# Latent attention in blocks of four query tiles, with the values stationary and the probabilities split and moving

**Profiler page.** One profiled execution on the slowest core, in us unless ns is written; L12 is line 12 of the kernel. 1 busy time (PEld: TensorE's weight loads), 2 busy tenths in 40 slices (PEclk: granted clock), 3 DMA queues, 4 the chain that ended last, 5 costly groups with the idle time before them and its releaser, 6 DMA issues.

```text
span 785.5 us, 16270 instructions
## 1 busy us (share of the span) xinstructions
PE 730.9 (93%) x5670; PEld 642.7 (82%) x5670; DVE 488.0 (62%) x966; ACT 373.6 (48%) x733; POOL 274.1 (35%) x294
## 2 busy tenths in 40 slices
PE   3969995999999979997899999999999999989898
PEld 3658884789999867785799999999999999989787
DVE  3575765698787624787566555555666666546663
ACT  4336552656666134257545554545454545422440
POOL 5256624344342305475222222222222222301410
PEclk9879999999999989999799999999999999999999
DMA  4024001940000000003000000000000000000001
GB/s 150 1 94 176 3 3 69 253 121 1 0 0 0 1 0 1 1 0 121 1 1 1 0 1 0 0 0 0 0 0 0 0 0 0 1 1 1 1 1 54
DMA packets 6088, 20.81 MB, mean 26 GB/s; under 512 B 864, under 2 KB 4576, under 8 KB 5344
## 3 DMA queue, kind: packets, MB, share of 16 engines
q1 hardware_dynamic: 6048, 20.25, 8.0%
HBM read 19.20 MB, written 1.05 MB: 26 GB/s over the span
## 4 chain that ended last, share of the span: by engine, by line
PE 83%; DVE 8%; ACT 4%; issue 3%; POOL 1%; DMA 1%; SPq 0%; DVEq 0%; ACTq 0%; POOLq 0%
PE PS L863 15%; PE PS L146 10%; PE PS L147 9%; PE PS L148 9%; PE PS L852 8%; PE PS L841 5%; PE PS L836 5%; PE PS L837 5%; PE PS L588 2%; PE PS L297 2%; PE PS L762 1%; PE PS L840 1%; PE PS L202 1%; PE PS L310 1%; DVE VS L1378 1%
## 5 line engine op out<-in xcount | busy, mean ns | idle before, releaser
L936 DVE TENSOR_REDUCE NM<-PS 128x128 f32 (+10 forms) x128 | 96.9, 758 | 89.3 <-PE PS L841 87.8
L863 PE MATMUL PS<-KV,PT 128*128 128x64 f32 x1152 | 142.8, 269 | 0.3 <-DVE QT L943 0.3
L863 PEld LDWEIGHTS PS<-KV,PT 128*128 128x128 f32 x1152 | 138.7, 192 | 0.5 <-DVE QT L943 0.5
L923 ACT ACTIVATE PB<-PS,NM 128x1024 f32<-128x1024 f32 (+1 forms) x64 | 61.1, 955 | 103.9 <-DVE NM L936 103.9
L911 POOL TENSOR_TENSOR QL<-QT,QH 128x1024 fp32r<-128x1024 f32 x15 | 35.4, 2362 | 158.2 <-ACT QH L901 158.2
L836 PE MATMUL PS<-KH,QH 128*128 128x384 f32 (+1 forms) x192 | 76.3, 397 | 6.1 <-DVE KL L1459 6.1
L841 PE MATMUL PS<-KH,QL 128*128 128x384 f32 (+1 forms) x192 | 76.6, 399 | 0.0
L874 DVE COPY PT<-PS 128x512 f32<-128x512 f32 (+3 forms) x128 | 74.6, 583 | 3.1 <-PE PS L852 2.6
L837 PE MATMUL PS<-KL,QH 128*128 128x384 f32 (+1 forms) x192 | 67.3, 351 | 0.0
L561 DVE SCALAR_TENSOR_TENSOR X<-PS,CMB,X 128x256 f32<-128x256 f32 x160 | 65.3, 475 | 0.0
L923 ACT ACTIVATE PBS<-PS,NM 128x128 f32<-128x128 f32 (+1 forms) x64 | 33.7, 527 | 50.8 <-DVE NM L936 33.5
(11 more groups left out here) (270 smaller groups left out, 1799.5 us busy)
## 6 DMA issues: line engine op xcount, KB each, us to landing
WO<-in_wo SPq DMA_DIRECT2D x1, 3072.0 KB, 28.6
UP<-in_up SPq DMA_DIRECT2D x1, 2560.0 KB, 9.4
DOWN<-in_down SPq DMA_DIRECT2D x1, 2560.0 KB, 15.2
WQN<-in_wqn SPq DMA_DIRECT2D x1, 1536.0 KB, 6.1
WV<-in_wv SPq DMA_DIRECT2D x1, 1536.0 KB, 13.7
GU<-in_gu SPq DMA_DIRECT2D x1, 1536.0 KB, 6.3
X<-in_x SPq DMA_DIRECT2D x2, 512.0 KB, 4.0
WRN<-in_wqr SPq DMA_DIRECT2D x1, 1024.0 KB, 30.3
```

Of the source, the lines that this page charges most:

```text
L863: last = nc.tensor.matmul(PS[:, O_BANK, 0:KVR], PT[:, n % 4, tile(sb % 4)], KV[:, sb, :], start=(sb == 0), stop=(sb == tt))
L923: nc.scalar.activation(p_view(i), s_view(i), ACT.Exp, bias=NM[:, col], accum_out=LS[:, col])\
L936: nc.vector.tensor_reduce(NM[:, bass.ds(8 * h + ORDER[i], 1)], s_view(i), axis=AX.X, op=ALU.max, negate=True)\
```

**Old kernel.**

| what | before |
|---|---|
| time, median of 3 | 789.56 us (786.38 to 791.37) |
| profiled execution | 787.26 us, span 785.5 us, mean granted clock 0.971 |
| busy over the span | TensorE 730.9, VectorE 488.0, ScalarE 373.6, GpSimd 274.1 us |
| 500 to 560 us, inside the attention | TensorE 60.00, VectorE 35.80, ScalarE 30.22, GpSimd 17.87 us |
| first scores of the first head | 375.4 us |
| last values of the last head end | 691.0 us |
| last addition of the output product to X begins | 725.5 us |

**Task.**

```python
q_latent, kv_latent = x @ wq_down, x @ wkv_down          # 192 and 64 channels
q_c = (q_latent @ wq_nope).reshape(b, t, H, DN); k_c = (kv_latent @ wk_nope).reshape(b, t, H, DN)
q_r, k_r = rope(q_latent @ wq_rope), rope(kv_latent @ wk_rope)
v = (kv_latent @ wv_up).reshape(b, t, H, D)
scores = einsum('bthd,bshd->bhts', [q_c, q_r], [k_c, k_r]) * scale
probs = softmax(where(causal, scores, min))
out = einsum('bhts,bshd->bthd', probs, v).reshape(b, t, H * D) @ wo
```

**Patch.** A head's queries are now taken in two blocks of four tiles (7 to 4, then 3 to 0), and the groups that are turned are those of one key tile and up to four query tiles: eight groups of the high block and four of the low. ScalarE copies each turned group as F32R (PTH), VectorE subtracts to get the low part (PTL), and both move through TensorE against one stationary tile that holds the high and the low latent values side by side (KVHL). The output comes out turned, 64 rows of the high values and 64 of the low; ScalarE copies the latter to SBUF and VectorE adds the two into QT. The inverse row sums go through DRAM to become a row that is the same on all partitions (RLB). GpSimd makes both parts of the next head's queries and keys, normalises two heads at once and splits the result (QTR), which is the stationary operand of the output product directly. The mask and its identity are F32R. The projection of the first four tiles is issued in two parts, the last pair of heads apart. Loads and buffers of the feed-forward layer move to other places; the drain of the last head and some semaphores, which change with it, are left out of the diff.

```diff
+        def unit_tile(i):
+            return NT - 1 - i
         def s_view(i):
+            keys = (unit_tile(i) + 1) * P
+            if i < HIGH:
+                b = 2 * (i % 2)
+                return PS[:, b:b + 2, :].rearrange("p b n -> p (b n)")[:, 0:keys]
+            return PS[:, i - HIGH, 0:keys]
+        def p_rows(tt):
+            return P1[:, tt - HIGH] if tt >= HIGH else P0[:, tt]
+        def group_tiles(n):
+            return (n, range(max(HIGH, n), NT)) if n < NT else (n - NT, range(n - NT, HIGH))
+        def group_cols(n):
+            return slice(group_tiles(n)[1][0] % HIGH * P, HIGH * P)
+        def pt_bank(n):
+            return PS[:, PT_BANKS + n % 3, group_cols(n)]
         def a_scores(pe, h, p, i):
             if i == 0:
+                if isinstance(h, int) and h == 0:
+                    pe.wait_ge(sem("a_hi"), 2)
+                    pe.wait_ge(sem("a_lo"), 2)
+                else:
+                    pe.wait_ge(sem("h_hi"), 2 * h)
+                    pe.wait_ge(sem("h_lo"), 2 * h)
+            if prev := back(h, i, (3, 2, 2, 2, 2, 3, 3, 4)[i], NT):
                 pe.wait_ge(sem("a_p"), 8 * prev[0] + prev[1] + 1)
+            s, tt = s_view(i), unit_tile(i)
+            keys = (tt + 1) * P
             for n0 in range(0, keys, 512):
                 n1 = min(keys, n0 + 512)
                 o = s[:, n0:n1]
...
+        def a_transpose(pe, h, n):
+            if n == 0:
+                pe.wait_ge(sem("a_p"), 8 * h + HIGH)
+            if n == NT:
+                pe.wait_ge(sem("a_p"), 8 * h + NT)
+            if prev := back(h, n, 3, GROUPS):
+                pe.wait_ge(sem("a_l"), GROUPS * prev[0] + prev[1] + 1)
+            sb, tiles = group_tiles(n)
+            for tt in tiles:
+                last = nc.tensor.transpose(PS[:, PT_BANKS + n % 3, tile(tt % HIGH)], p_rows(tt)[:, tile(sb)], IDF[:, :])
+            last.then_inc(sem("a_t"), 1)
+        def a_values(pe, h, n):
+            if n == 0 and not (isinstance(h, int) and h == 0):
+                pe.wait_ge(sem("a_n"), 2 * h)
+            if n == NT:
+                pe.wait_ge(sem("a_n"), 2 * h + 1)
+            pe.wait_ge(sem("a_l"), GROUPS * h + n + 1)
+            sb, cols = group_tiles(n)[0], group_cols(n)
+            nc.tensor.matmul(PS[:, O_BANK, cols], KVHL[:, sb, :], PTH[:, n % 4, cols], start=(sb == 0), stop=False,
+                             skip_group_check=True)
+            nc.tensor.matmul(PS[:, O_BANK, cols], KVHL[:, sb, :], PTL[:, n % 4, cols], start=False,
+                             stop=(n in (NT - 1, GROUPS - 1)), skip_group_check=True).then_inc(sem("a_o"), 1)
+        def a_group_hi(act, h, n):
+            act.wait_ge(sem("a_t"), GROUPS * h + n + 1)
             if prev := back(h, n, 4, GROUPS):
...
+        def a_group_lo(dve, h, n):
+            dve.wait_ge(sem("a_h"), GROUPS * h + n + 1)
+            cols = group_cols(n)
+            nc.vector.tensor_tensor(PTL[:, n % 4, cols], pt_bank(n), f(PTH[:, n % 4, cols]), ALU.subtract)\
+                .then_inc(sem("a_l"), 1)
...
+        def head_split(pool, h, p):
+            src = QT[:, bass.ds(h, 1), :].rearrange("p o t -> p (o t)")
+            r = ring_rows(p)
+            if isinstance(h, int) and h == 1:
+                pool_wait(pool, "qk_t", 4 * NT)
+            else:
+                pool_wait(pool, "a_s", 8 * (h - 1))
+            nc.gpsimd.tensor_copy(QH[:, p, :], src).then_inc(sem("h_hi"), 1)
+            pool_wait(pool, "h_hi", 2 * h - 1)
+            nc.gpsimd.tensor_tensor(QL[:, p, :], src, f(QH[:, p, :]), ALU.subtract).then_inc(sem("h_lo"), 1)
+            pool_wait(pool, "h_lo", 2 * h - 1)
+            nc.gpsimd.tensor_copy(KH[r, p, :], key_rows(h, p)).then_inc(sem("h_hi"), 1)
+            pool_wait(pool, "h_hi", 2 * h)
+            nc.gpsimd.tensor_tensor(KL[r, p, :], key_rows(h, p), f(KH[r, p, :]), ALU.subtract).then_inc(sem("h_lo"), 1)
+            pool_wait(pool, "h_lo", 2 * h)
+        def a_exp(act, h, p, i):
+            first = isinstance(h, int) and h == 0
+            act.wait_ge(sem("a_m"), 8 * h + i + 1)
+            if i == 0 and not first:
+                act.wait_ge(sem("a_t"), GROUPS * (h - 1) + NT)
+                if not (isinstance(h, int) and h == 1):
+                    act.wait_ge(sem("a_rl"), h - 1)
+            if i == HIGH and not first:
+                act.wait_ge(sem("a_t"), GROUPS * (h - 1) + GROUPS)
+            tt = unit_tile(i)
+            c = NT * p + tt
+            nc.scalar.activation(p_rows(tt)[:, 0:(tt + 1) * P], s_view(i), ACT.Exp, bias=NM[:, c:c + 1],
+                                 accum_out=LS[:, c:c + 1]).then_inc(sem("a_p"), 1)
+        def a_max(dve, h, p, i):
+            dve.wait_ge(sem("a_s"), 8 * h + i + 1)
+            c = NT * p + unit_tile(i)
+            nc.vector.tensor_reduce(NM[:, c:c + 1], s_view(i), axis=AX.X, op=ALU.max, negate=True).then_inc(sem("a_m"), 1)
+        def a_out_low(act, h, block):
+            act.wait_ge(sem("a_o"), GROUPS * h + (NT if block else GROUPS))
+            if not (isinstance(h, int) and h == 0 and block):
+                act.wait_ge(sem("a_n"), 2 * h + 1 - block)
+            nc.scalar.copy(OLO[:], PS[KVR:P, O_BANK, :]).then_inc(sem("a_ol"), 1)
+        def a_out(dve, h, p, block):
+            dve.wait_ge(sem("a_ol"), 2 * h + 2 - block)
+            dst = QT[ring_rows(p), bass.ds(h - p, 1), 512 * block:512 * block + 512].rearrange("p o t -> p (o t)")
+            nc.vector.tensor_tensor(dst, PS[0:KVR, O_BANK, :], OLO[:], ALU.add).then_inc(sem("a_n"), 1)
...
+        def sp_sums(sp, h, p, q):
+            sp.wait_ge(sem("a_rl"), h + 1)
+            if h >= 2:
+                sp.wait_ge(sem("rl_in"), 16 * (h - 1))
+            sp.dma_start(SUMS[p], RL[:, NT * p:NT * p + NT]).then_inc(sem("rl_out"), 16)
+            sp.wait_ge(sem("rl_out"), 16 * (h + 1))
+            if h >= 2:
+                sp.wait_ge(sem("a_on"), 2 * q)
+            row = SUMS[p].rearrange("p t -> (p t)").unsqueeze(0).to_broadcast([DR, T])
+            sp.dma_start(RLB[ring_rows(p), :], row).then_inc(sem("rl_in"), 16)
+        def a_normalise(pool, q):
+            pool_wait(pool, "a_n", 4 * q + 4)
+            pool_wait(pool, "rl_in", 32 * q + 32)
+            o = QT[:, bass.ds(2 * q, 1), :].rearrange("p o t -> p (o t)")
+            by_tile = QT[:, bass.ds(2 * q, 1), :].rearrange("p o (n t) -> p (o n) t", n=NT)
+            hi = QTR[:, bass.ds(2 * q + 1, 1), :].rearrange("p o t -> p (o t)")
+            lo = QTR[:, bass.ds(2 * q, 1), :].rearrange("p o t -> p (o t)")
+            nc.gpsimd.tensor_tensor(by_tile, by_tile, RLB[:].rearrange("p (t n) -> p n t", n=NT), ALU.mult).then_inc(sem("a_on"), 1)
+            pool_wait(pool, "a_on", 2 * q + 1)
+            nc.gpsimd.tensor_copy(hi, o).then_inc(sem("a_on"), 1)
+            pool_wait(pool, "a_on", 2 * q + 2)
+            nc.gpsimd.tensor_tensor(lo, o, f(hi), ALU.subtract).then_inc(sem("o_lo"), 1)
...
+        def pe_head(pe, h, p, first=False):
+            def turn(*groups):
+                for n in groups:
+                    a_transpose(pe, h - 1, n)
+            def values(*groups):
+                for n in groups:
+                    a_values(pe, h - 1, n)
+            a_scores(pe, h, p, 0)
+            if not first:
+                turn(8, 9)
+                values(6, 7)
+            a_scores(pe, h, p, 1)
+            if not first:
+                turn(10, 11)
+            a_scores(pe, h, p, 2)
+            if not first:
+                values(8, 9)
+            a_scores(pe, h, p, 3)
+            a_scores(pe, h, p, 4)
+            if not first:
+                values(10, 11)
+            a_scores(pe, h, p, 5)
+            a_transpose(pe, h, 0)
+            a_transpose(pe, h, 1)
+            a_scores(pe, h, p, 6)
+            a_scores(pe, h, p, 7)
+            a_transpose(pe, h, 2)
+            a_transpose(pe, h, 3)
+            for n in (0, 2):
+                a_values(pe, h, n)
+                a_values(pe, h, n + 1)
+                a_transpose(pe, h, n + 4)
+                a_transpose(pe, h, n + 5)
+            a_values(pe, h, 4)
+            a_values(pe, h, 5)
...
+        def act_head(act, h, p, first=False):
+            for i in range(HIGH):
+                if not first:
+                    a_group_hi(act, h - 1, NT + i)
+                a_exp(act, h, p, i)
+                if i == 0 and not first:
+                    a_out_low(act, h - 1, 1)
+            for i in range(HIGH):
+                a_exp(act, h, p, HIGH + i)
+                if i == 0 and not first:
+                    a_out_low(act, h - 1, 0)
+                a_group_hi(act, h, i)
+            for n in range(HIGH, NT):
+                a_group_hi(act, h, n)
+        def dve_head(dve, h, p, first=False):
+            if not first:
+                a_weights_sum(dve, h - 1, 1 - p)
+            a_max(dve, h, p, 0)
+            if not first:
+                a_group_lo(dve, h - 1, 8)
+                a_out(dve, h - 1, 1 - p, 1)
```

(224 more changed lines are left out.)

127 lines of the change are left out of this document (24 added, 103 removed).

**After the run.** Run time went down by 1.6%.

The kernel takes 776.38 us (775.2 to 776.87) where the kernel before, with one more run beside it, takes 788.65 us: a ratio of 0.984, interval 0.981 to 0.988. That is 12 us faster; 799 us was forecast.

The account below looks back on a forecast made before the run. TensorE set the attention's pace before; afterwards alternating VectorE and ScalarE were to stretch each head. 789.6 + 18 (attention) - 9 (output product) + 1 (value split) = about 799 us, 8 in 10 between 764 and 820.

Parts of the forecast that it names:

- the attention's term: Attention stage: a head takes about 20.7 us instead of about 19.6, 16 times 1.1, 18 us lost.
- The term behind the attention: Output product: the 64 transposes go, with the first wait for copy and subtraction; about 9 us gained.
- the mechanism: Attention: wide values matmuls cut TensorE's work to about 16.9 us a head, but the head's order makes VectorE and ScalarE alternate.
- little other work: Attention: transposes of groups 0 to 7 wait for the head's exponentials, score tiles have two buffers; TensorE has little else.
- TensorE's own work: Attention: values fall from 7.7 to about 4.5 us a head, TensorE's total to about 16.9 us.
- The term that was mis-sized: Attention: a head after the change takes about 20.7 us, an estimate from following one head through three engines.
- The hand sums: Attention, work per head: VectorE 14.2 us (subtractions, maxima, two sums), ScalarE 14.3 us (exponentials, high copies, two low-half copies).
- the head that was followed: Attention: maximum, exponential, copy, subtraction and values of one head in three engines' issue order, about 20.7 us.
- The strongest way to the other side: Attention: ScalarE and VectorE overlap better, a head takes 18.3 us, the kernel about 760 us; no separate chance given.
- The split of the values ahead of the attention: Ahead of attention: splitting the values costs perhaps 1 us.
- stay hidden: Attention: GpSimd's splits and normalisation, about 10 us a head, cost no time.

**Why the prediction was wrong.**

The forecast was slower by 10 us: 18 us lost in the attention, 9 gained behind it, 1 lost ahead of it. Measured is faster by 12 us. The step that failed is the attention's term: a head was to become 1.1 us longer and stayed as long as it was. The term behind the attention held.

**The main cause of the gain is the output product.** Its outputs now come out of the attention turned, normalised and split, so the 64 transposes on TensorE and the wait for the first copy and subtraction are gone. From the last values to the last addition to X it was 34.5 us before and is 23.7 after, 10.8 us of a span that fell by 10.7. With 64 transposes put back there, of data that nothing waits for, the kernel took 782.85 us and not 776.38: 6.5 us of the 12 are TensorE's time for them (7.1 us in this stretch of the trace). The other 4 us or so were not tried alone. In the trace before, the stretch from the last values to the first matmul of the product takes about 5 us (normalisation 1.05, eight transposes 1.98, high copy 0.59, subtraction 0.70, and short waits). About 1.1 us of that is the clock: the first eight transposes ran at a granted clock of 0.50, behind a wait of TensorE for the normalisation, and later sets of eight took 0.87 us. After, the first matmul follows the last values within 0.3 us, because the product begins with the seven pairs of heads that are done. Forecast were 9 us for the transposes and the wait for copy and subtraction: the term was right, 1.8 us too small.

**The attention hardly gained or lost.** From the first scores to the last values it took 315.6 us before and takes 313.6 after; a head's pitch in the middle was 19.45 us and is 19.56. The forecast saw the mechanism: values in wide matmuls take work from TensorE, and VectorE and ScalarE, one waiting for the other, then hold it up. TensorE's busy time in a stretch of 60 us fell from 60.0 to 54.4, and the 1.7 us a head that it saved became 1.8 us of waiting. That these waits, and not TensorE's work as a whole, keep the head from getting shorter is shown. With the addition of the output's low half moved behind the next row maximum on VectorE, in both places of a head and with no work changed, a head took 18.12 us and the kernel 756.88. With ScalarE copying that low half twice, the kernel took 799.63 us. With three more matmuls a head for TensorE where it waits, it took 774.46 us and the pitch was 19.53. Two things in the forecast were too simple. TensorE was said to have little other work then, but the chain of waits of one head of 19.35 us runs through TensorE for 10.6 us and through VectorE, ScalarE and the steps between them for 8.7. And TensorE's own work was put at 16.9 us a head, but with the addition moved it was busy 57.6 of 60 us, which is 17.4 us of 18.12.

**The term that was mis-sized is the head after the change: 20.7 us forecast, 19.56 measured.** Against the 19.6 us that was assumed for the head before, 20.7 makes the 18 us and the wrong sign. The durations of single instructions were right; adding them up was not. The hand sums, 14.2 us a head for VectorE and 14.3 for ScalarE, put each instruction behind the full duration of the one before. In the trace VectorE is busy 40.87 and ScalarE 38.06 us of 60, which is 13.3 and 12.4 us a head, because instructions of one engine overlap. In one head the exponential of 1.12 us that starts at 513.80 is followed by the read of its sum at 514.82, 0.10 us early; three high copies in a row take 1.63 us where three means of 0.585 make 1.755; three subtractions in a row take 1.83 us where three means of 0.688 make 2.06. That is 0.06 to 0.12 us for each pair. On that head's chain of waits there are only five such pairs, 0.5 us together by the starts and durations of the timeline. If the hand sum went along that chain, overlap accounts for about half of the 1.1 us. Where the other 0.6 us were lost stays open, because of the head that was followed only the sum is on record.

The Trainium skill, page "ScalarE: Activation LUTs", section "What ACT_TABLE_LOAD costs", says that activations back to back overlap by about 93 ns. No two activations stand directly behind each other here; an exponential and the read of its sum overlap by 0.10 us, the same size, and the copies by 0.06 us.

**The strongest way to the other side was named, and came half true.** It was that the two engines overlap better than followed, down to 18.3 us a head and 760 us in all. They did, but to 19.56. It took the other order on VectorE to get there: 18.12 us and 756.88.

**Small terms.** The split of the values ahead of the attention was put at 1 us. The first scores come 0.9 us later, but kernels with the same code up to there began them anywhere from 371.8 to 379.4 us, so no run shows this term. The end, which was not forecast, takes 61.2 us and not 60.0: its first 11 wide matmuls run at half clock (0.43 us apart, not 0.23), where before there were five. With the transposes put back, and the same code behind them, there were five too and the end took 60.0 us, so the change is not shown to cause this.

GpSimd, with splits and normalisation of 27 to 33 us in 60 (about 10 us a head, as forecast), was forecast to stay hidden, and no wait of TensorE in the attention is ended by it.

**What to carry to other kernels.**

When an engine that is busy 100% is relieved, the order of instructions on the engines that feed it can decide what the stage gains: read from the trace which instruction stands in the queue ahead of one whose input is ready. Here an addition waited 1.55 us for another engine's copy, with a maximum behind it whose scores were done; exchanging the two, there and at a second such place of the head, brought 19.5 us, more than the whole change. When chains are summed, take the distance of starts in a run of instructions and not their mean durations: an error of 1.1 us in a head, perhaps half of it from such overlaps, became 18 us over 16 heads. And a single trace does not show a difference of a microsecond in a stage whose clock changes from execution to execution: look at the same stage in other runs.

**What was not expected of the hardware.**

Repeating gaps of TensorE need not mean that buffers are too few: the Trainium skill, page "Perfetto Trace Analysis", section "Optimization Strategy", names SBUF or PSUM running out as what a repeated gap can mean. Here the gaps repeated in every head, and more than half of them went (54.4 to 57.6 busy us of 60) with the same buffers, by an order alone. In the chain of waits of one head TensorE did begin a tile of scores when an exponential had freed its buffer; whether more buffers would have done the same was not tried.

The clock fell in some heads and not in others whose waits look the same. In the kernel after, the granted clock is 1.00 from 440 to 700 us with waits of TensorE of up to 0.9 us at a time. With the low half copied twice TensorE stood idle 1.47 us at one place of a head, and behind it the clock was 0.50 from 511 to 514 us; heads that had taken 20.75 us took up to 22.07. But another idle time of 1.47 us, up to 467.90 us, was followed by 1.00 in the same kernel, so what makes the clock fall is not shown.
